# A graph layer's edge sums: 36 counted and 16 gathered tiles a step, one-hot codes compared two at a time

## The diff under test

A step has 36 counted tiles in six sets and 16 gathered ones, for 30 in five sets and 22. The destination window of a gathered section narrows from 100 to 76 columns (`WG`), the rings of edge rows and of destination one-hots from five sets to four, and a step's counts widen from 150 to 180 columns. The codes `key` and `row` are stored twice, side by side. A set's `zhot` and `rhot` are each made by one compare of two tensors over six tiles, with the last axis of length 2 running over the two copies, where there were twelve compares of a tensor with one value per partition.

```diff
--- before.py
+++ after.py
@@ -32,7 +32,7 @@
 
 
 
-    SETS, ST, GT = 5, 6, 22
+    SETS, ST, GT = 6, 6, 16
     CT = SETS * ST
     T = CT + GT
     NSTEP = (NT - 1) // T
@@ -40,14 +40,14 @@
     assert NSTEP % 2 == 0 and 0 < TAILG <= GT
     WT = 7
     WS = 30
-    WG = 100
+    WG = 76
     COVER = 21
     AB = 3
     AR = -(-NBLK // AB)
-    RING = 5
+    RING = 4
     WC = SETS * WS
     NBASE = SETS + 1
-    DRING = 5
+    DRING = 4
 
     PER_COUNT, PER_SUM, PER_GATHERED = (3, 4), 1, 1
 
@@ -121,8 +121,6 @@
 
 
 
-        key = sb("key", [P, NTP], F16)
-        row = sb("row", [P, NTP], F16)
         rel = sb("rel", [P, NTP], BF16)
         gat_src = sb("gat_src", [P, NSTEP + 1, GT], I16)
         gat_flat = gat_src[:, :, :].rearrange("p i g -> p (i g)")
@@ -137,6 +135,8 @@
         e_last = sb("e_last", [P, D])
 
         zk = sb("zk", [P, ZW], F16)
+        key2 = sb("key2", [P, NTP, 2], F16)
+        row2 = sb("row2", [P, NTP, 2], F16)
         iota_b = sb("iota_b", [P, P], BF16)
         ident_b = sb("ident_b", [P, P], BF16)
         ident = sb("ident", [P, P])
@@ -462,8 +462,11 @@
             bt, relf, chk = tmp
             link(nc.vector.tensor_copy(bt, psf[:, 0:NTP]))
             link(nc.vector.tensor_tensor(relf, idxT[:, 0], bt, ALU.subtract))
-            nc.vector.tensor_copy(row[:, :], idxT[:, 2])
-            nc.vector.scalar_tensor_tensor(out=key[:, :], in0=idxT[:, 1], scalar=float(WT), in1=relf, op0=ALU.mult, op1=ALU.add)
+            for d in range(2):
+                nc.vector.tensor_copy(row2[:, :, d], idxT[:, 2])
+            for d in range(2):
+                last = nc.vector.scalar_tensor_tensor(out=key2[:, :, d], in0=idxT[:, 1], scalar=float(WT), in1=relf, op0=ALU.mult, op1=ALU.add)
+            link(last)
             link(nc.vector.scalar_tensor_tensor(out=idxT[:, 1], in0=idxT[:, 1], scalar=float(P), in1=idxT[:, 2], op0=ALU.mult, op1=ALU.add))
             nc.vector.tensor_copy(gat_src[:, :, :], idxT[:, 1, 0:(NSTEP + 1) * T].rearrange("p (i t) -> p i t", t=T)[:, :, CT:T]).then_inc(tables_ok, 1)
 
@@ -552,10 +555,12 @@
                     r = (SETS * b + s) % DRING
                     nc.vector.tensor_tensor(dhot[:, r], iota_b[:, 0:WS].unsqueeze(1).to_broadcast([P, ST, WS]),
                                             rel[:, bass.ds(i * T + s * ST, ST)].unsqueeze(2).to_broadcast([P, ST, WS]), ALU.is_equal)
-                    for k in range(ST):
-                        t = i * T + (s * ST + k)
-                        nc.vector.tensor_scalar(zhot[:, (SETS * b + s) % 2, k, :], zk[:, :], key[:, bass.ds(t, 1)], None, ALU.is_equal)
-                        last = nc.vector.tensor_scalar(rhot[:, (SETS * b + s) % 2, k, :], zk[:, 0:P], row[:, bass.ds(t, 1)], None, ALU.is_equal)
+                    t = i * T + s * ST
+                    for hot, w, code in ((zhot, ZW, key2), (rhot, P, row2)):
+                        last = nc.vector.tensor_tensor(
+                            hot[:, (SETS * b + s) % 2].rearrange("p k (w d) -> p k w d", d=2),
+                            zk[:, 0:w].rearrange("p (w d) -> p w d", d=2).unsqueeze(1).to_broadcast([P, ST, w // 2, 2]),
+                            code[:, bass.ds(t, ST), :].unsqueeze(2).to_broadcast([P, ST, w // 2, 2]), ALU.is_equal)
                     last.then_inc(hot_ready, 1)
 
                 def one_step(i, u, b, kind):
```

## The computation

```python
def _layer(node_feats, edge_feats, eps, W1, b1, gamma1, beta1, W2, b2, gamma2, beta2, src, dst):
    n = node_feats.shape[0]                         # 6250 nodes, 128 features, 206250 edges, dst sorted
    m = node_feats[src] + edge_feats
    summed = segment_sum(m, dst, num_segments=n)
    deg = segment_sum(ones(len(m)), dst, num_segments=n)
    hv_new = summed / maximum(deg, 1.0)[:, None]
    h = (1.0 + eps[0]) * node_feats + hv_new
    h = relu(batchnorm(h @ W1 + b1, gamma1, beta1))
    return relu(batchnorm(h @ W2 + b2, gamma2, beta2))

h = maximum(layernorm(x), 0.0)
x = x + _layer(h, edge_attr_128, ...)
```

## Baseline

| | |
|---|---|
| time, median of 3 | 1526.53 us (1522.6 to 1527.45) |
| profiled execution, span | 1524.6 us |
| TensorE matmul busy | 1113.8 us (73%) |
| TensorE weight load busy | 1059.0 us (69%) |
| VectorE busy | 760.0 us (50%) |
| ScalarE busy | 418.3 us (27%) |
| GpSimd busy | 1156.2 us (76%) |
| moved by DMA | 169.69 MB, 111 GB/s on average |
| share of the chain that ended last | GpSimd 50%, TensorE 16%, DMA 14%, issue 12%, VectorE 5% |

### Profiler output for the unedited kernel

How to read it: one execution, slowest core, us unless ns; L and a number is a source line. 1 busy time by engine, 2 the same in 40 slices (tenths; PEclk the granted TensorE clock), 3 DMA queues, 4 the chain that set the end, 5 groups by cost and what they waited for, 6 DMA issues and landing times.

```text
span 1524.6 us, 37769 instructions
## 1 busy us (share of the span) xinstructions
PE 1113.8 (73%) x13001; PEld 1059.0 (69%) x13002; DVE 760.0 (50%) x2580; ACT 418.3 (27%) x781; POOL 1156.2 (76%) x717
## 2 busy tenths in 40 slices
PE   1043888695968788695979777795868776887687
PEld 1033887595967788695968777795868776887644
DVE  6981444363544544452544545453535545453266
ACT  1811222131312222130312222231212222222065
POOL 0738888888888888888888888888888888888320
PEclk9655898698988889796988899897979898898898
DMA  4455655565645656565655656565654566553122
GB/s 135 129 131 91 124 116 114 96 141 111 126 91 122 124 110 129 97 142 100 125 103 114 124 120 131 95 138 104 124 116 93 120 126 124 105 123 56 18 81 85
DMA packets 332057, 169.69 MB, mean 111 GB/s; under 512 B 16184, under 2 KB 329504, under 8 KB 331712
## 3 DMA queue, kind: packets, MB, share of 16 engines
q1 hardware_dynamic: 227316, 118.84, 27.9%
q0 software_dynamic: 98208, 44.74, 24.5%
q10 hardware_dynamic: 6316, 3.20, 0.8%
HBM read 158.61 MB, written 8.10 MB: 109 GB/s over the span
## 4 chain that ended last, share of the span: by engine, by line
POOL 50%; PE 16%; DMA 14%; issue 12%; DVE 5%; SPq 1%; ACT 0%; POOLq 0%; DVEq 0%; ACTq 0%
POOL stage L328 50%; DMA stage<-in_edge_attr 9%; PE ps L735 9%; DMA stage<-h_rows,idx_ring 4%; PE ps L759 2%; PE ps L832 2%; PE ps L736 1%; PE ps L810 1%; DMA stage<-in_x 1%; DVE acc L480 1%; SPq L261 1%; PE ps L819 1%; DVE acc L513 0%; DVE stage L447 0%; DVE acc L467 0%
## 5 line engine op out<-in xcount | busy, mean ns | idle before, releaser
L328 POOL DMA_INDIRECT stage<-h_rows,idx_ring x681 | 1108.1, 1627 | 221.8 <-issue 204.5
L759 PE MATMUL ps<-stage,hp 128*128 128x150 f16 x4557 | 692.7, 240 | 0.0
L735 PE MATMUL ps<-ghot,stage 128*128 128x100 f32 x1362 | 288.4, 333 | 202.5 <-DMA stage<-h_rows,idx_ring 191.3
L759 PEld LDWEIGHTS ps<-stage,hp 128*128 128x128 bf16 x4557 | 398.1, 106 | 2.5
L735 PEld LDWEIGHTS ps<-ghot,stage 128*128 128x128 f32 x1362 | 250.0, 229 | 207.2 <-DMA stage<-h_rows,idx_ring 195.6
L394 ACT ACTIVATE stage<-ps 128x510 f16<-128x510 f32 (+1 forms) x465 | 235.8, 580 | 569.6 <-PE ps L726 569.6
L726 PE MATMUL ps<-stage,rhot 128*128 128x119 f16 x2790 | 347.8, 244 | 14.8 <-issue 14.7
L557 DVE TENSOR_SCALAR stage<-zk,key 128x358 f16<-128x358 f16 x930 | 320.9, 345 | 0.0
L735 PE MATMUL ps<-dhot,stage 128*128 128x30 f32 x1860 | 270.8, 259 | 0.3 <-issue 0.3
L735 PEld LDWEIGHTS ps<-dhot,stage 128*128 128x128 f32 x1860 | 265.4, 193 | 0.5 <-issue 0.5
L726 PEld LDWEIGHTS ps<-stage,rhot 128*128 128x128 f16 x2790 | 232.1, 108 | 17.9 <-issue 17.9
(11 more groups left out here) (109 smaller groups left out, 518.9 us busy)
## 6 DMA issues: line engine op xcount, KB each, us to landing
stage<-in_edge_attr SPq DMA_DIRECT2D x155, 384.0 KB, 3.9
stage<-in_edge_attr SPq DMA_DIRECT2D x60, 704.0 KB
stage<-h_rows,idx_ring POOLq DMA_INDIRECT x681
stage<-in_x ACTq DMA_DIRECT2D x4, 768.0 KB, 10.1
h_rows<-stage SPq DMA_DIRECT2D x1, 3072.0 KB
out_x<-acc SPq DMA_DIRECT2D x12, 256.0 KB
tables<-acc SPq DMA_DIRECT2D x1, 1664.0 KB, 8.7
acc<-in_src SPq DMA_DIRECT2D x1, 768.0 KB
```

The costliest lines, as they stand in the source:

```text
L328: gp.indirect_dma_start(rows, None, h_rows[:, :], bass.IndirectOffsetOnAxis(ap=idx_ring[:, b, k:k + 1], axis=0), compute_op=op).then_inc(l ...
L735: nc.tensor.matmul(sums[b][:, 0, col:col + w], edges, hot, start=False, stop=True, skip_group_check=True)
L759: last = nc.tensor.matmul(out, hp[:, j, a, :], cnt[:, b, a, :], start=(out is last_prod and a + j == 0), stop=True, skip_group_check=True)
```

## Expected

Gathers bound the kernel before, TensorE the one after: 37.0 + 3.3 + 1.8 - 3.4 - 1.5 = 37.2 us a step, 5.1 less, 31 times: 158 us. With setup 3 and last product 2 us against, forecast 1366 us, range 1325 to 1425.

## Measured

Run time went down by 8.4%.

| | before | after |
|---|---|---|
| time, median of 5 | 1526.53 us (1522.6 to 1530.55) | 1401.09 us (1392.34 to 1403.96) |
| profiled execution, span | 1524.6 us | 1390.6 us |
| TensorE matmul busy | 1113.8 us (73%) | 1204.8 us (87%) |
| mean granted TensorE clock | 0.846 | 0.865 |
| VectorE busy | 760.0 us (50%) | 659.5 us (47%) |

The ratio of the times, after to before, is 0.9163, 95% interval 0.9123 to 0.9203: faster by 8.4%. I forecast 1366 us and a range of 1325 to 1425.

A forecast was written before the change was run, and what follows sets the result against it.

The forecast's parts named there:

- wait for gathers: TensorE's wait for GpSimd's gathers, 5.3 us a step, would go, leaving a step of 37.0 us instead of 42.3.
- the stretch the forecast took: A profiled 514.6 us of the kernel before, where TensorE waited 64.3 us for gathers in 12.2 steps.
- The time hardly depends on the compares: VectorE's two new compares, 3.2 or 1.7 us, either fit in a 5 us set, with two buffers between.
- The way to the other side: Long two-input compares delay GpSimd's descriptor writing: 2.65 us a gather for 1.92, kernel near 1535 us; slower had chance 0.05.
- the clock term: First gathered tiles ran at a granted clock near 0.7 behind each wait; without the wait, 1.5 us a step return.
- sets, with a sixth and a wider product: TensorE's counted sets: a sixth adds about 3.3 us a step, product matmuls widened from 150 to 180 columns 1.8 us.
- gathered section, the work: Gathered float32 matmuls fall from 8.8 us a step to about 5.4, with six tiles fewer and 76 columns for 100.
- setup: Before the steps, setup pays about 3 us for the doubled codes.
- the last product: The last product was to cost 2 us.

## Review

### Why the prediction was right, and where it missed

**The main cause is the split.** Six tiles fewer a step are gathered, GpSimd no longer bounds the step, and TensorE does. With the split alone (36 counted and 16 gathered tiles a step for 30 and 22, with its narrower window and smaller rings) and the old twelve compares a set, the kernel took 1391.16 us, a ratio to the kernel before of 0.911, where the whole change had 0.916 (1401.09 us) with overlapping intervals. TensorE's wait for gathers went from 5.8 us a step (5.3 in the stretch the forecast took) to nothing in every step after the first, and its share of the chain that ended last from 16% to 76%. That much I forecast.

**"The time hardly depends on the compares": right here.** I had left open whether the two compares take 3.2 or 1.7 us a set; the trace shows 1.8 us. VectorE's set with the destination one-hot takes 2.0 us, for 2.9 in the mean with twelve compares, and TensorE's set takes 5.0. The Trainium skill, on the page "VectorE: DVE Perf Modes", section "What auto-detection actually checks", says that a compare of two tensors gets the double rate when every tensor is 16-bit with step one. The trace agrees: 2,148 elements took 1.27 us, while the compare with a float32 output took 1.41 us for 1,216. That is what storing the codes twice is for.

**The way to the other side was a real mechanism with too high a price.** I named that long two-input compares hold up the gathers, and that 2.65 us a gather would make the kernel slower. Under the same split a gather took 1705 ns busy with the new compares and 1582 ns with the old, so 2.0 us with the 0.3 us between two. Sixteen are 32 us of a 38.5 us step. In the old split, where GpSimd is the bound, the wide compare alone made the kernel 2.1% slower (1559.88 us). The half of the change about compares thus shows no gain in the new split, and its larger part is a loss in the old one.

**The step that failed is the clock term, "without the wait I take back 1.5 us".** I took the half clock in the gathered section for an effect of the wait ahead of it alone. In the kernel before, the section took 9.2 us in the mean and 7.5 at full clock, so 1.7 us a step were there to be won. The wait went and the half clock stayed: 18 of 29 gathered sections ran slowed, though TensorE had been busy 11.51 of the 12.00 us before one of them and all through it. The mean of all 29 is 7.1 us where one at full clock takes 4.8. So the sections lost 2.3 us a step where I had put the loss at next to nothing. Behind ten of the slowed ones the next step's first set also took about 5.0 us for 3.6, another 0.5 us a step; a shorter stop at the turn of the loop, which comes after every second step, gave about as much back.

What replaced the wait as the cause is the order of the work. The product's 147 matmuls, which multiply the last step's counts with h, are dealt out at 27 a set. With five sets 12 were left for the gathered tiles; with six none is, and from the middle of the sixth set to the end of the step TensorE has only the tiles' own matmuls. With 3 and 2 product matmuls instead of 3 and 4 per counted tile, so that 21 were left for the gathered section, no section ran slowed and the kernel took 1307.0 us, a ratio of 0.856. With the product left as it was and a matmul of zeros added ahead of each gathered tile, it took 1361.84 us (0.891): more work, less time. Of the 3.1 us a step that the spread product saved, about 0.6 remain when only steps at full clock are compared (33.5 and 36.8 us without and with the loop's turn, for 34.0 and 37.5); the rest is the clock.

**The other terms nearly held.** Part by part, in us a step, the forecast beside the means of steps 2 to 30:

| part of TensorE's step | forecast | measured |
|---|---|---|
| wait for gathers | -5.3 | -5.8 |
| sets, with a sixth and a wider product | +5.1 | +4.5 |
| gathered section, the work | -3.4 | -2.7 (7.5 to 4.8 at full clock) |
| gathered section, the clock | -1.5 | +0.6 (1.7 to 2.3 lost) |
| turn of the loop | 0 | -0.4 |
| sum | -5.1 | -3.8 |

The measured rows hold the clock and the short waits as they were, and the work of the section is smaller by the 12 product matmuls that left it. One set of 5.13 us stood for all in the forecast, but sets alternated between 4.4 and 5.1 us before and 4.65 and 5.35 after. The wider product thus cost 0.25 us for the 27 matmuls of a set, about 1.4 us a step against 1.8.

**That the total came out near is in part luck.** The steps gave 110.7 us in 29 where the forecast has 148. The first step (14.6 us), the last (10.1) and the setup (1.4 us lost) gave 23.3 us together; by my terms they were worth 5 us. Those 18 us were not foreseen; without them the kernel would by this estimate have ended near 1419 us, just inside the range of 1325 to 1425. My own sum was also added up wrong: 158 us less, and 5 us more for setup and the last product, give 1373 us and not 1366.

The Trainium skill, page "TensorE: Matmul & The Clock Gate", section "What's actually happening", has the clock set by how busy the engine has been. Its section "HAM oscillation" tells of an engine that waits between bursts. The kernel before fits that: its 23 slowed sections stood behind waits of 1.6 to 11 us, and the six with a shorter wait or none ran at full clock. The slowed sections of the kernel after don't fit it: TensorE has no gap in them that the trace shows, and the trace decides.

Left open: why zero matmuls kept only 19 of 29 sections at full clock where the product kept all. The zeros may be the reason, or the end of the sixth set, which stays without product there; the two were not tried apart. Nor were the narrower window and the smaller rings tried without the split.

### What to carry to other kernels

When one engine's wait is taken away, look again at what the next engine does, and at its clock, stretch by stretch: a mean duration that rises while the operands shrink is the sign. Background matmuls that are dealt out between others should last to the end of the step, and the rate has to be set again whenever the number of slots changes; one constant was worth 94 us here, three quarters of what the change itself brought. Judge a change that couples two ideas by each alone: here one carried it, and of the other no gain could be seen, while its larger part cost 2.1% where GpSimd was the bound.

### What the runs showed of the hardware

- TensorE's granted clock fell to its lower level, 1.2 GHz, in stretches where the engine was never idle (9.20 of 9.20 us busy at 0.50), and more matmuls there raised it again: the mean clock of the span went from 0.865 to 0.921 with zero matmuls added and to 0.930 with product matmuls moved there.
- Compares of two SBUF tensors lengthen GpSimd's indirect DMAs: 1705 ns a gather against 1582 with one-value compares. The Trainium skill, page "SBUF — State Buffer", section "Who interferes with whom", says that such an instruction contends with a GpSimd instruction that reads SBUF, which agrees. It also says that instructions of this kind (`tensor_tensor`) had not stalled DMAs in its own probe, and gives as an inferred reason that the writing of descriptors needs the write interface, which they do not take; in these runs the gathers as a whole did lengthen. In GpSimd's timeline of the kernel before (start us, us), the gather issued while VectorE's compare of 2,200 elements ran (from 643.18 us, 2.44 us long) took 2.52 us for 1.55, and the one already running when the compare began took its usual 1.54:

```profile
642.97 1.54 POOL L328 DMA_INDIRECT stage<-h_rows,idx_ring  x1 [0.30 <-issue]
644.82 2.52 POOL L328 DMA_INDIRECT stage<-h_rows,idx_ring  x1 [0.30 <-issue]
```

- Only gathers issued during such a compare are lengthened, and one-value compares hardly do it. In the kernel after, 98 gathers were issued while the wide compare of two tensors ran: 2.18 us each in the mean. With the same split and one-value compares, 125 were issued during the wide ones: 1.56 us. In both kernels, gathers that met no VectorE instruction took 1.55 us. So did the 72 of the kernel after that had been issued before the wide compare began, with VectorE idle.
